# Graph attention on one core: a lag of one step, value projections beside the scores, batches written out

## The edit

- The lag is one step instead of two, and the last step of a half is added to `pv` and `rowsum` in step 0 of the next half (of the next batch, in L1 and L3). The weighted scores have two slots instead of three in L1 and L3.
- Values have two buffers in L1 and L3; the next batch's are projected in steps 7 and 9 of the second half, with four maxima between the products, and GpSimd adds their bias one step later.
- The maxima are spread anew over the steps (`MAX_STEPS`): none in step 0 and in the last two, 12 or 16 at the step of the query and key projections. Their transposition is in step 14 instead of 15, and SyncE issues their rows ahead of the stacks of the next operands.
- The residual tile is the output tile: VectorE adds the closing PSUM tile to it in place; before, ScalarE copied the tile out and GpSimd added the residual.
- All eight batches are written out on each engine; there are no loops and no register counts left in these layers.

```diff
-LAG = 2
-P_SLOTS = 3
+LAG = 1
-MAX_STEPS = (4,) * QK_STEP + (8, 4, 4, 0)
-CLOSE_STEPS = (7, 9)
+CLOSE_STEPS = V_STEPS = (7, 9)
+MAX_STEPS = {"L0": (0,) + (4,) * 11 + (16, 4, 0, 0), "L1": (0, 4, 4, 4, 4, 4, 4, 6, 4, 6, 4, 4, 12, 4, 0, 0)}
+MAX_STEPS["L3"] = MAX_STEPS["L1"]
+MAX_ROWS_STEP = 14
...
+    p_slots = 3 if is_l0 else 2
+    def p_slot(g, s):
+        return (g * STEPS + s) % p_slots
-        v_sb = sb("v", [P, NC, D])
+        v_bufs = [sb(f"v{i}", [P, NC, D]) for i in range(1 if is_l0 else 2)]
+            y = [res[:, j * HC:(j + 1) * HC, :] for j in range(2)]
...
-            if s == STEPS - 1 and here:
+            if s == MAX_ROWS_STEP and here:
                 maxima.append(("max_rows", nb, ng))
...
         def second_jobs(maxima, others):
-            n = 6 if len(maxima) > 4 else 3
+            n = {True: 3, len(maxima) > 4: 6, len(maxima) > 8: 10}[True]
...
# SyncE
                 if here:
+                    max_rows(b, 0)
                     stack(b, 1, 0)
-                    max_rows(b, 0)
...
-                if not last:
-                    stack(b + 1, 0, 0)
                 if here:
                     max_rows(b, 1)
                 if not last:
+                    stack(b + 1, 0, 0)
                     stack_biases(b + 1, 0)
...
# TensorE, phase
                     if s >= LAG:
                         attend(b, g, s - LAG)
                         sum_probs(b, g, s - LAG)
+                    elif g == 1:
+                        attend(b, 0, STEPS - LAG)
+                        sum_probs(b, 0, STEPS - LAG)
+                    elif not (first or is_l0):
+                        attend(b - 1, 1, STEPS - LAG)
+                        sum_probs(b - 1, 1, STEPS - LAG)
                     second = second_jobs(maxima, others)
+                    between = []
                     if s == QK_STEP and not last:
-                        between = [(b, j) for j in maxima[2:6]]
-                        project_qk(b + 1, g, 0, between[0:2])
-                        project_qk(b + 1, g, 1, between[2:4])
-                        second = second[len(between):]
+                        between = [(b, j) for j in maxima[2:10]]
+                        half = len(between) // 2
+                        project_qk(b + 1, g, 0, between[:half])
+                        project_qk(b + 1, g, 1, between[half:])
+                    if g == 1 and s in V_STEPS and not (last or is_l0):
+                        between = [(b, j) for j in maxima[2:6]]
+                        project_v(b + 1, V_STEPS.index(s), between)
                     if g == 0 and not (first or is_l0) and s in CLOSE_STEPS:
-                        close_half(b - 1, CLOSE_STEPS.index(s), False)
-                    for j in second:
+                        between = [(b, j) for j in maxima[2:6]]
+                        close_half(b - 1, CLOSE_STEPS.index(s), False, between)
+                    for j in second[len(between):]:
                         do_job(b, j)
-                attend(b, g, STEPS - 2)
-                sum_probs(b, g, STEPS - 2)
-                if g == 1 and not (last or is_l0):
-                    project_v(b + 1, 0)
-                attend(b, g, STEPS - 1)
-                sum_probs(b, g, STEPS - 1)
-                if g == 1 and not (last or is_l0):
-                    project_v(b + 1, 1)
+                if g == 1 and (is_l0 or last):
+                    attend(b, 1, STEPS - LAG)
+                    sum_probs(b, 1, STEPS - LAG)
...
# ScalarE, exps
-                wait_from(act, pv_done, n - (P_SLOTS - 1) if s >= P_SLOTS else step_no(b, g, 0))
+                wait_from(act, pv_done, step_no(b, 0, 0) if is_l0 and g == 0 and s < p_slots else n - (p_slots - 1))
...
# ScalarE, phase
+                    if g == 1 and s in V_STEPS and not (last or is_l0):
+                        copy_v(b + 1, V_STEPS.index(s))
+                    if s == LAG - 1 and g == 1:
+                        copy_pv(b, 1)
+                    if s == LAG - 1 and g == 0 and not (first or is_l0):
+                        copy_pv(b - 1, 3)
...
# VectorE, after the second maxima of steps 7 and 9 of the first half
+            def add_close(b, j):
+                if is_l1:
+                    dve.wait_ge(res_loaded[0], (b + 1) * DMA)
+                else:
+                    dve.wait_ge(c_biased, b * 2 + j + 1)
+                dve.wait_ge(c_made, b * C_TILES + j + 1)
+                dve.tensor_tensor(y[j], y[j], big_slot()[:, :].rearrange("p (c d) -> p c d", d=D), ALU.add
+                                  ).then_inc(out_ready if is_l1 else y_ready, 1)
...
# GpSimd, phase
-                        if s - 1 in CLOSE_STEPS:
-                            add_residual(b - 1, CLOSE_STEPS.index(s - 1))
+                    if g == 1 and s - 1 in V_STEPS and not (last or is_l0):
+                        bias_v(b + 1, V_STEPS.index(s - 1))
...
# each engine
-            graph(0, True, False)
-            with pe.Fori(1, last_b) as b:
-                ring_readers(b)
-                graph(b, False, False)
-            ring_readers(last_b)
-            graph(last_b, False, True)
+            for b in range(BATCH):
+                graph(b, b == 0, b == last_b)
```

More of the change, by code:

```diff
@@ L36 @@
 QK_STEP = 12
-MAX_STEPS = (4,) * QK_STEP + (8, 4, 4, 0)
-assert sum(MAX_STEPS) == MAX_UNITS
-CLOSE_STEPS = (7, 9)
+CLOSE_STEPS = V_STEPS = (7, 9)
+MAX_STEPS = {"L0": (0,) + (4,) * 11 + (16, 4, 0, 0), "L1": (0, 4, 4, 4, 4, 4, 4, 6, 4, 6, 4, 4, 12, 4, 0, 0)}
+MAX_STEPS["L3"] = MAX_STEPS["L1"]
+assert all(sum(steps) == MAX_UNITS for steps in MAX_STEPS.values())
+MAX_ROWS_STEP = 14
 WEIGHT_LOADS = {"L0": (8, 8), "L1": (9, 0), "L3": (3, 3)}
@@ L56, in wait_from @@
         eng.wait_ge(sem, count)
-def p_slot(s):
-    return s % P_SLOTS
 def edge_jobs(g, s, last):
@@ L82, in attention_layer @@
     last_b = BATCH - 1
+    p_slots = 3 if is_l0 else 2
+    max_steps = MAX_STEPS[name]
+    def p_slot(g, s):
+        return (g * STEPS + s) % p_slots
     with ExitStack() as ctx:
@@ L103, in attention_layer @@
         split_lo = [sb(f"split_lo{i}", [P, N], F32R) for i in range(2)]
-        probs = sb("probs", [P, P_SLOTS, 2, 2, HALF])
+        probs = sb("probs", [P, p_slots, 2, 2, HALF])
         ot = sb("attended_t", [P, G, N])
-        y = [sb(f"y{i}", [P, HC, D]) for i in range(1 if is_l0 else 2)]
         sums = sb("sums", [P, HALF])
@@ L140, in attention_layer @@
                     for i in range(2)]
-            y.insert(0, xbuf)
+            y = [xbuf, sb("y1", [P, HC, D])]
         if is_l1:
@@ L181, in attention_layer, with v_of @@
         sums_inverted, ot_ready, last_ot_ready = sem("sums_inverted"), sem("ot_ready"), sem("last_ot_ready")
-        c_made, c_copied, c_biased, y_ready, h2_ready, gelu_done, out_ready, out_mid = (
-            sem(c) for c in ("c_made", "c_copied", "c_biased", "y_ready", "h2_ready", "gelu_done", "out_ready", "out_mid"))
+        c_made, c_biased, y_ready, h2_ready, gelu_done, out_ready, out_mid = (
+            sem(c) for c in ("c_made", "c_biased", "y_ready", "h2_ready", "gelu_done", "out_ready", "out_mid"))
         def step_no(b, g, s):
             return b * (G * STEPS) + g * STEPS + s
+        def v_of(b):
+            return v_bufs[b % len(v_bufs)]
         def norm_no(b, q):
@@ L237, in jobs_at @@
             if here:
-                u0 = sum(MAX_STEPS[:s])
-                maxima = [("max", nb, ng, u) for u in range(u0, u0 + MAX_STEPS[s])]
+                u0 = sum(max_steps[:s])
+                maxima = [("max", nb, ng, u) for u in range(u0, u0 + max_steps[s])]
             if is_l0 and g == 1 and s >= 8:
@@ L350, in load_residual @@
             def load_residual(b):
+                wait_from(sp, stored, b * (2 * DMA))
                 sp.dma_start(res[:, :, :], x_in[bass.ds(b, 1), :, :].rearrange("o (c p) d -> p (o c) d", p=P)
@@ L471, in graph @@
                         load_x(b + 1, 1)
-                    if s == 11 and not (first or is_l0):
+                    if s == (13 if is_l3 else 11) and not (first or is_l0):
                         store(b - 1, 0)
@@ L512, in graph @@
                     load_adj(b + 1, 1, 1)
+                    max_rows(b + 1, 0)
                     stack(b + 1, 1, 0)
-                    max_rows(b + 1, 0)
                     for h in range(1, GH):
@@ L523, in graph @@
                     max_rows(b + 1, 1)
-            graph(0, True, False)
-            with sp.Fori(1, last_b) as b:
-                graph(b, False, False)
-            graph(last_b, False, True)
+            for b in range(BATCH):
+                graph(b, b == 0, b == last_b)
             sp.wait_ge(stored, BATCH * 2 * DMA)
@@ L603, in project_qk, with project_v @@
                         mm.then_inc(qk_made, 1)
-                    for now, j in between[nh:nh + 1]:
-                        do_job(now, j)
-            def project_v(b, j):
```

(99 more changed lines are left out.)

12 lines of the change are left out of this document (1 added, 11 removed).

## What the kernel has to compute

```python
def L1(x, adjacency):                       # 8 heads of 32
    Q, K, V = (x @ W + b for each).reshape(B, N, H, hd)
    scores = einsum('bihd,bjhd->bhij', Q, K) / sqrt(hd)
    scores += (a[:, :, None] + c[:, None, :] + b_g + log(adjacency + 1e-9))[:, None]
    return einsum('bhij,bjhd->bihd', softmax(scores), V).reshape(B, N, D) + x

def L3(x, adj):
    logits = q @ k.T / sqrt(DK) + log(clip(adj, 1e-8))[:, None]
    out = (softmax(logits) @ v) @ Wo.T + bo
    return layer_norm(x + out, gamma, beta)

# L0: the same attention with layer norm before it, weights times (0.25 + 0.75 adj),
#     an output projection, and a feed-forward part of 1024 with gelu behind it
```

## Where the time went without the edit

| | |
|---|---|
| time, median of 3 | 5959.51 us (5959.28 to 5961.18) |
| the profiled execution: its time, its span | 5968.08 us, 5966.3 us |
| TensorE (PE) busy | 5251.9 us, 88% |
| VectorE (DVE) busy | 3800.3 us, 64% |
| GpSimd (POOL) busy | 2621.7 us, 44% |
| ScalarE (ACT) busy | 2483.9 us, 42% |
| granted TensorE clock, mean | 0.915 |

### Profiler output for the unedited kernel

How to read it: one execution, slowest core, us unless ns; L and a number is a source line. 1 busy time by engine, 2 the same in 40 slices (tenths; PEclk the granted TensorE clock), 3 DMA queues, 4 the chain that set the end, 5 groups by cost and what they waited for, 6 DMA issues and landing times. The chain is left out here.

```text
span 5966.3 us, 78415 instructions
## 1 busy us (share of the span) xinstructions
PE 5251.9 (88%) x25344; PEld 2663.5 (45%) x25344; DVE 3800.3 (64%) x5502; ACT 2483.9 (42%) x2944; POOL 2621.7 (44%) x1363
## 2 busy tenths in 40 slices
PE   6989888889888887899999999788879989999997
PEld 3444444444444534444444444377734444344433
DVE  5756464646565533767676676477667767776774
ACT  2534343443435251344444444455514444444444
POOL 1424242433334261456555565500024655555556
PEclk7999999999999997899999999889969999898988
DMA  4223131312222112223323233233232232323230
GB/s 123 70 64 83 52 88 40 88 58 70 73 58 76 52 42 62 71 74 93 91 61 88 77 90 85 66 110 110 92 96 63 76 86 71 85 61 89 72 90 28
DMA packets 333027, 450.52 MB, mean 76 GB/s; under 512 B 62322, under 2 KB 226546, under 8 KB 332618
## 3 DMA queue, kind: packets, MB, share of 16 engines
q1 hardware_dynamic: 332618, 445.17, 26.8%
HBM read 222.89 MB, written 68.52 MB: 49 GB/s over the span
## 5 line engine op out<-in xcount | busy, mean ns | idle before, releaser
L1344 POOL TENSOR_TENSOR L_probs<-L_probs,L_edge_t 128x1024 f32<-128x1024 f32 x768 | 1876.7, 2444 | 2268.2 <-ACT L_probs L919 2257.8
L1096 DVE TENSOR_REDUCE L_max_part<-L_small 128x1 f32<-128x512 f32 x2880 | 1870.6, 685 | 1131.3 <-PE L_small L623 1098.5
L623 PE MATMUL L_small<-L_k_stack,L_q_stack 96*128 96x512 f32 (+1 forms) x2880 | 1318.2, 506 | 209.6 <-DVE L_max_part L1096 156.1
L919 ACT ACTIVATE L_probs<-L_big 128x1024 f32<-128x1024 f32 x768 | 786.8, 1024 | 1474.0 <-PE L_big L654 1473.4
L1141 DVE TENSOR_TENSOR L_probs<-L_big,L_edge_t 128x1024 f32<-128x1024 f32 x768 | 937.4, 1221 | 396.0 <-ACT L_big L919 389.7
L654 PE MATMUL L_big<-L_q_stack,L_k_stack 98*128 98x512 f32 (+1 forms) x3072 | 1002.1, 439 | 126.8 <-DVE L_probs L1141 66.4
L623 PEld LDWEIGHTS L_small<-L_k_stack,L_q_stack 96*128 96x128 f32 (+1 forms) x2880 | 543.2, 198 | 1073.9 <-DVE L_max_part L1096 635.3
L670 PE MATMUL L_pv<-L_probs,L_v 128*32 128x512 f32 x6144 | 897.3, 659 | 0.4
L676 PE MATMUL L_rowsum<-L_probs,ones 128*32 128x512 f32 x6144 | 855.7, 631 | 0.0
L919 ACT ACTIVATE L_big<-L_big 128x1024 f32<-128x1024 f32 x768 | 782.0, 1018 | 34.2 <-PE L_big L654 33.4
L654 PEld LDWEIGHTS L_big<-L_q_stack,L_k_stack 98*128 98x128 f32 (+1 forms) x3072 | 588.3, 204 | 437.4 <-DVE L_probs L1141 161.6
(11 more groups left out here) (128 smaller groups left out, 4540.7 us busy)
## 6 DMA issues: line engine op xcount, KB each, us to landing
L_edge_t<-adj_turned SPq DMA_DIRECT2D x256, 256.0 KB, 5.1
L_q_stack<-L_split_hi SPq DMA_DIRECT2D x384, 128.0 KB, 2.3
L_k_stack<-L_split_hi SPq DMA_DIRECT2D x384, 128.0 KB, 2.4
L_adj<-in_adj SPq DMA_DIRECT2D x128, 256.0 KB, 3.0
adj_turned<-L_edge_t SPq DMA_DIRECT2D x128, 256.0 KB, 2.1
L_adj<-in_adj SPq DMA_DIRECT2D x64, 512.0 KB, 3.6
L_q_stack<-L_split_lo SPq DMA_DIRECT2D x192, 128.0 KB, 2.4
L_k_stack<-L_split_lo SPq DMA_DIRECT2D x192, 128.0 KB, 2.4
```

What stands on the lines that cost most here:

```text
L623: pe.matmul(tile[:, :], qs[g][0:k_max, h, c * P:(c + 1) * P], ks[g][0:k_max, h, mh * HALF:(mh + 1) * HALF], start=True, stop=True).then_in ...
L919: act.activation(out, tile[:, :], ACT.Exp).then_inc(exp_done, 1)
L1096: dve.tensor_reduce(max_part[:, h * NC + c, mh:mh + 1], tile[:, :], AX.X, ALU.max).then_inc(max_taken, 1)
L1344: pool.tensor_tensor(pr, pr, et[:, mc, None, nh * HALF:(nh + 1) * HALF].to_broadcast([P, 2, HALF]), ALU.mult).then_inc(probs_ready[0], 1)
```

## Timing with the edit

The kernel needs nearly the same time, 0.47% more.

The kernel after takes 5993.79 us (median of 5 runs, 5980.41 to 5996.52). Against the kernel before, run beside it (5961.18 us), the ratio is 1.0047, 95% interval 1.0034 to 1.0061: about 0.5% slower, where 340 us less had been forecast.

The account below looks back on a forecast made before the run. TensorE was taken to set the pace in L1 and L3. Boundaries won 360 us, less 60 given back, plus 40 in L0: 340 us, so 5620 us, range 5480 to 5800.

Parts of the forecast that it names:

- drained ends of batches and halves: Batch and half boundaries of L1 and L3: removing both drains and the end-of-half maxima wins 215 plus 145 us, 360 us.
- VectorE's added residual falls where TensorE has extra work: Closing, twice per batch: VectorE's 1.2 us addition coincides with extra TensorE work; no cost entered in the sum.
- 15 us lost per batch boundary: Between batches in L1 and L3: 34.5 us pass for 19 us of work; some 15 us at each of 14, 215 us.
- 9 us per half boundary: Between halves in L1 and L3, without value projections: an estimated 9 us won at each of 16, 145 us.
- 2 us given back per boundary: Ends of halves: steps without maxima to fill them and the maxima's rows cost 2 us at each of 30 boundaries, 60 us.
- 40 us won in L0: Layer L0: the same waits as in L1 and L3, diluted, give 40 us.
- The rival named in the prediction: L1 and L3: waits for GpSimd's weighing cost 1 us in each of 512 steps, 6130 us; chance of slower 0.07.
- TensorE sets the pace: Attention layers L1 and L3: TensorE is the limit, losing time to idling and granted clock, about 390 us at most to win.

## Afterwards

### Why the prediction was wrong

**The main cause.** The forecast took the drained ends of batches and halves as 360 us of lost time, gave 60 us back for the maxima at the ends of the halves, added 40 us for L0, and set the rest at nothing. But the change moved two things onto TensorE's path that the forecast had set at nothing, the edge tiles' loads and the closing addition. Each is worth about 60 us, and together they ate more than all that it won. The drain between batches was not only lost time: it was the time in which SyncE, one DMA issue of about 0.6 us after the other, worked through the next batch's operand stacks and came to the edge tiles. In the kernel before, SyncE issued the first of these loads at about the batch's first score (at the boundaries of the middle batches of L1 and L3 from 1.4 us ahead of it to 0.3 behind); in the kernel after, 6.3 to 8.9 us behind it. A batch boundary of L3 before:

```profile
5782.35 0.85 SPq L291 DMA_DIRECT2D L_edge_t<-adj_turned  x2
5782.94 0.82 PE L654 MATMUL L_big<-L_q_stack,L_k_stack 98*128 98x512 f32 x2
```

So the late edge tiles hold GpSimd in L1 (its wait for them grew from 38.2 to 98.5 us) and VectorE in L3, and through them TensorE, which stands idle for 4.3 us per batch in steps 1 and 2 in L1 and for 3.6 us in L3. GpSimd's wait in L1 after:

```profile
POOL L_edge_t L1328 <- DMA L_edge_t<-adj_turned: 98.5, 26, 14.1
```

With only the first four edge loads issued in the batch before, the new kernel took 5933.8 us instead of 5993.8; the same edit in the old kernel changed nothing (ratio 0.9999), so something that the change took away had hidden them. That it was the drain is read from the traces and was not tested by itself: the change also put the maxima's rows ahead of the first stack in SyncE's queue, so that TensorE can start sooner while twelve stack issues, not six, lie between the rows and these loads, and no run put that order back alone.

The other is the closing. VectorE's in-place addition of the residual frees the closing PSUM tile as its last work of the step, so that the next scores wait 1.44 us for it, 28 times (40.3 us in all), and behind the wait in L1's timeline the products took 1.77 us against 1.07; with ScalarE's copy and GpSimd's addition put back the kernel took 5934.7 us. With both mended, the early loads and the old closing together, it took 5875.0 us, 86 us below the kernel before.

**"VectorE's added residual falls where TensorE has extra work": failed.** The forecast priced the addition by its 1.2 us, saw TensorE busy beside it, and set it at nothing. That is true of VectorE's busy time and beside the point. What counts is when the tile comes free: TensorE has only one more pair of scores (0.64 us) to do before it needs that tile, against a maximum, the 1.21 us of the addition and its start. It looked free; with the closing put back the kernel was 59 us faster.

**15 us lost per batch boundary, all of it to be had: mis-sized.** The forecast took 34.5 us between two batches of L3, less 19 us of work. Steps 15 and 0 to 2 around a batch boundary fell by 8.0 us in L1 and by 13.4 in L3. Of that 8.8 and 9.3 us came back as the value projections in steps 7 to 10 of the second half, work that the estimate had counted as staying. Net: 0.8 us more in L1, 4.1 less in L3, instead of 15 less. With the two waits mended the net is 2.9 and 9.9 us less. Less was lost there than the forecast had it. Three undisturbed steps of 4.17 us, one more group of products and the two value projections of 3.72 us come to about 22 us of work, not 19 (an estimate from the trace of the kernel before). And the 15 us were read off one boundary of L3, while L1's took 6 us less (30.7 against 36.6 us).

**9 us per half boundary: about right.** It fell by 6.8 us in L1 and by 10.0 in L3, of which step 14 gave some back (next). The forecast showed no rows for this term.

**2 us given back per boundary for the maxima at the ends of the halves: too little.** The forecast had the wait for the negated maxima go and only part of the rows' transfer show. In fact the two waits together grew from 108.3 us to 128.6 (87.8 + 20.5 against 74.3 + 54.3). Step 14 has four maxima less, but now holds their transposition with its wait, and takes 1.5 to 2.2 us more; step 12, that of the projections, takes 1.3 to 1.9 us more with the maxima moved to it. The end of a half in L3 shows why the negation is late (start us, us, engine, line):

```profile
5305.63 2.56 DVE L1123 TENSOR_TENSOR L_split_lo<-L_split_lo,L_split_hi 128x1024 fp32r<-128x1024 f32 x1
5308.28 0.15 DVE L1094 TENSOR_REDUCE L_neg_max<-L_max_part 128x32 f32<-128x64 f32 x1
5308.38 0.32 SPq L348 DMA_DIRECT2D recips_by_row<-L_recip_col  x1
5308.49 0.39 PE L647 MATMUL L_small<-ident,L_neg_max 128*32 128x128 f32 x1 [3.18 <-DVE L_neg_max L1094]
5308.81 1.94 PE L675 MATMUL L_pv<-L_probs,L_v 128*32 128x512 f32 x8
5309.23 0.28 DVE L1104 TENSOR_TENSOR L_max_lo<-L_small,L_max_hi 32x128 fp32r<-32x128 f32 x1
5309.82 0.56 SPq L352 DMA_DIRECT2D L_recip_bc<-recips_by_row  x1
5310.43 0.56 SPq L331 DMA_DIRECT2D L_q_stack<-L_max_hi  x1
5311.03 0.59 SPq L331 DMA_DIRECT2D L_q_stack<-L_max_lo  x1
```

A split of the next operands stands ahead of the negation in VectorE's queue; TensorE waits 3.18 us, and its products then take 1.94 us again, as at the old boundaries. The rows are ready at 5309.51, but in SyncE's queue they stand behind the two transfers of the softmax sums' reciprocals, and are issued at 5310.43 and 5311.03. The last of the rows then also lands later than it did before. From its issue to its landing, first in the kernel before, then after:

```profile
DMA to landing us min/median/max: 2.1/2.2/3.7
DMA to landing us min/median/max: 2.1/4.2/6.7
```

Before, six stack issues lay between the reciprocals' broadcast and the rows, and now none; whether that is the reason was not tested. Moving the negation ahead of the split did not help: its wait fell to 23.8 us, the rows' rose to 143.8, and the time rose by 11 us. The reciprocals' transfers still stood ahead of the rows, which were issued no sooner, and the last of them took 5.0 us to land (median). So shortening this one link did not shorten the chain to the rows.

**40 us won in L0: 16 measured.** From its first to its last score L0 took 2089 us before, 2073 after and 2078 with both waits mended: 16 and 11 us less.

**The rival named in the prediction, that the lag of one makes every step of L1 and L3 wait for GpSimd, did not happen.** The steps without extra work still take 4.17 us, and with the lag put back to two in these layers the kernel took 6001.0 us, no less. In L0, which this rival left out, TensorE does wait for GpSimd's weighing where it did not wait for it before. The kernel after, its first 2380 us:

```profile
PE L_pv L675 <- POOL L_probs L1342: 40.2, 28, 3.3
```

No run put L0's lag back, so what this wait costs there stays open.

**What was right:** TensorE sets the pace, and the granted clock rose: for the same 25,344 matmuls its busy time fell by 89 us. Half clock became rarer at the boundaries. In step 15 and steps 0 to 2 the middle batches spent 19 us of a batch at half clock in L1 and 30 in L3 before, and between 9 and 10 in each after. But it did not rise because TensorE stopped less, for its idle time rose by 101 us; what raised it was not tested. Even with both waits mended its idle time is 737 us, against 714 before, while its busy time is 113 us below. What that kernel gains over the kernel before is all clock; the stops were exchanged, not removed.

**What stays open.** Between the kernel with both waits mended and the forecast of 5620 us lie 255 us. The largest part is the batch boundary, which won 2.9 and 9.9 us per batch instead of 15 (about 120 us over seven batches of each layer); L0 accounts for 29 us. Much of the rest stands in step 14 and in the other steps that took over work. No run shortened the chain from VectorE's last maxima over the rows' transfer to the next scores. Writing the batches out was not measured alone; instructions fell from 78,415 to 68,844, and the idle time put down to issue before the row sums' weight loads is as before (526.4 and 522.1 us).

### What to carry to other kernels

Before a drain or a bubble is counted as time to be won, list what every other queue does in it, the DMA queue above all: loads that land in time only because the compute engines stand still become waits as soon as they do not. When a reader of a PSUM tile changes engine, ask when in the new engine's order the tile comes free and how much the writer can still do until then, not how long the new instruction is. And when one wait in a chain is shortened, look at whether its last link comes any earlier.

### What the hardware showed that was not expected

VectorE's split, whose median is 1.22 us, took 2.56 us while GpSimd ran an elementwise multiplication of the output (5304.77 to 5307.11):

```profile
5304.77 2.34 POOL L1386 TENSOR_TENSOR L_residual<-L_residual,L_gamma_bc 128x1024 f32<-128x1024 f32 x1
5310.37 2.36 POOL L1390 TENSOR_TENSOR L_residual<-L_residual,L_beta_bc 128x1024 f32<-128x1024 f32 x1
5310.57 3.24 DVE L1123 TENSOR_TENSOR L_split_lo<-L_split_lo,L_split_hi 128x1024 fp32r<-128x1024 f32 x1
```

The split that began at 5305.63 ended at 5308.19, 1.08 us after GpSimd's instruction ended at 5307.11: it ran as if it had started only then. The second one took 3.24 us beside a GpSimd addition and ended at 5313.81, again 1.08 us after it. The Trainium skill, SBUF — State Buffer, section "SBUF: two separate sides", says that a VectorE operation with two SBUF inputs and a GpSimd operation that reads SBUF take turns on a shared port pair, each for a whole instruction; the trace agrees, with these 1.08 us both times.

SyncE's DMA issues followed each other at about 0.6 us, so that the stacks of one half, 24 transfers, hold its queue for about 14 us (an estimate from the rows).

```profile
5221.54 0.59 SPq L325 DMA_DIRECT2D L_k_stack<-L_split_hi  x1
5222.17 0.59 SPq L325 DMA_DIRECT2D L_k_stack<-L_split_lo  x1
```
